# Second query projection moved behind the second weighted sum, with masked queries made one head group at a time

### What does this kernel compute?

```python
TOPK, NUM_HEADS, B, N, S, D = 10, 16, 8, 224, 750, 512     # x (8, 224, 512), ctx_1024 (8, 750, 512), f32
scores = jnp.einsum('bnd,d->bn', x, score_w[0]) + score_b[0]
_, topk_idx = jax.lax.top_k(scores, TOPK)
sparse_hidden = jnp.take_along_axis(x, topk_idx[:, :, None], axis=1)
Wq, Wk, Wv = jnp.split(in_proj_w, 3, axis=0)
bq, bk, bv = jnp.split(in_proj_b, 3)
q = (sparse_hidden @ Wq.T + bq).reshape(B, TOPK, H, dh).transpose(0, 2, 1, 3)
k = (ctx_1024 @ Wk.T + bk).reshape(B, -1, H, dh).transpose(0, 2, 1, 3)
v = (ctx_1024 @ Wv.T + bv).reshape(B, -1, H, dh).transpose(0, 2, 1, 3)
logits = jnp.einsum('bhqd,bhkd->bhqk', q, k) / np.sqrt(dh)
attn = jax.nn.softmax(logits, axis=-1)
o = jnp.einsum('bhqk,bhkd->bhqd', attn, v).transpose(0, 2, 1, 3).reshape(B, TOPK, D)
return x.at[jnp.arange(B)[:, None], topk_idx].set(o @ out_w.T + out_b)
```

### What was edited?

`transpose_picked` moves three multiplications later in the second `weigh` (from the 18th place to the 21st), and `project_queries(1)` moves from the 21st place to behind that stage. For batches 2 to 7 VectorE had run, for each half, one addition of the bias into `q_sb` and one multiplication by the head mask into `q_diag`. It now runs one fused instruction for each `e`, straight from PSUM to a new tile `q_pairs` whose order is head, batch, query, and only after all four the two additions into `q_sb`, which the key bias needs. `fold_pairs` no longer waits for all masked queries: in its first step it waits for each `e` by itself. It reads the new tile through a rearranged view.

```diff
--- before.py
+++ after.py
@@ -111,8 +111,8 @@
         row_idx = sb("row_idx", [BQ, 1], U32)
         picked = sb("picked", [BQ, D])
         picked_T = [sb(f"picked_T{g}", [P, DT, b1 * TOPK]) for g, (b0, b1) in enumerate(GROUPS)]
-        q_diag = [sb(f"q_diag{g}", [P, DT, b1 - b0, HPT, TOPK])
-                  for g, (b0, b1) in enumerate(GROUPS)]
+        q_diag = [sb("q_diag0", [P, DT, FIRST, HPT, TOPK])]
+        q_pairs = sb("q_pairs", [P, DT, HPT, GROUPS[1][1] - GROUPS[1][0], TOPK])
         q_sb = [sb(f"q_sb{g}", [P, DT, b1 - b0, TOPK]) for g, (b0, b1) in enumerate(GROUPS)]
         qk = sb("qk", [P, B, QK_STEPS, HQ])
         key_heads = sb("key_heads", [P, DT, QUAD])
@@ -180,7 +180,7 @@
         parts_done = [sem(f"parts_done{t}") for t in range(DT)]
         gathered = sem("gathered")
         picked_T_ps, picked_T_done = [[sem(f"{name}{g}") for g in range(2)] for name in ("picked_T_ps", "picked_T_done")]
-        q_ps, q_biased, q_done = sem("q_ps"), sem("q_biased"), sem("q_done")
+        q_ps, q_biased, q_done, pair_q_done = sem("q_ps"), sem("q_biased"), sem("q_done"), sem("pair_q_done")
         qk_ps, qk_done = sem("qk_ps"), sem("qk_done")
         pair_done, low_copied, high_copied = sem("pair_done"), sem("low_copied"), sem("high_copied")
         first_logits, logits_done, max_step, shift_spread, shift_done = sem("first_logits"), sem("logits_done"), sem("max_step"), sem("shift_spread"), sem("shift_done")
@@ -533,6 +533,28 @@
                         head_mask[:, :].unsqueeze(1).unsqueeze(3).broadcast_to([P, 2 * nb, HPT, TOPK]), ALU.mult)\
                         .then_inc(q_done, 1)
 
+            def spread_pairs():
+                b0, b1 = GROUPS[1]
+                nb = b1 - b0
+                for e in range(DT):
+                    dve.wait_ge(q_ps, 3 + e // 2)
+                    nc.vector.scalar_tensor_tensor(
+                        out=q_pairs[:, e, :, :, :].rearrange("p h b q -> p h (b q)"),
+                        in0=query_ps[1][e // 2][:, (e % 2) * nb * TOPK:(e % 2 + 1) * nb * TOPK]
+                        .unsqueeze(1).broadcast_to([P, HPT, nb * TOPK]),
+                        scalar=bias_sb[:, 0, e:e + 1],
+                        in1=head_mask[:, :].unsqueeze(2).broadcast_to([P, HPT, nb * TOPK]), op0=ALU.add, op1=ALU.mult)\
+                        .then_inc(pair_q_done, 1)
+
+            def keep_queries():
+                b0, b1 = GROUPS[1]
+                nb = b1 - b0
+                for half in range(2):
+                    es = slice(2 * half, 2 * half + 2)
+                    nc.vector.tensor_tensor(
+                        q_sb[1][:, es, :, :], query_ps[1][half][:, 0:2 * nb * TOPK].rearrange("p (t b q) -> p t b q", t=2, b=nb),
+                        bias_sb[:, 0, es].unsqueeze(2).unsqueeze(3).broadcast_to([P, 2, nb, TOPK]), ALU.add).then_inc(q_biased, 1)
+
             def copy_pairs():
                 b0, b1 = GROUPS[1]
                 for step in range(QK_STEPS):
@@ -699,7 +721,8 @@
             move_idx()
             sum_probs(0, 0)
             sum_probs(1, 1)
-            spread_queries(1)
+            spread_pairs()
+            keep_queries()
             copy_pairs()
             spread_key_dot(1)
             for b in range(2, B):
@@ -803,7 +826,6 @@
 
             def fold_pairs():
                 w = HPT // 2 * TOPK * (GROUPS[1][1] - GROUPS[1][0])
-                pe.wait_ge(q_done, 4)
                 pe.wait_ge(shifted, 2 * GROUPS[0][1])
                 for step in range(QK_STEPS):
                     if step >= 2:
@@ -813,11 +835,13 @@
                         pe.wait_ge(mix_out[0], GROUPS[0][1])
                         pe.wait_ge(mix_out[1], GROUPS[0][1])
                     for e in range(DT):
+                        if step == 0:
+                            pe.wait_ge(pair_q_done, e + 1)
                         for r in range(2):
                             rows = slice(r * P // 2, (r + 1) * P // 2)
                             last = nc.tensor.matmul(pair_ps[step % 2][r][:, e * w:(e + 1) * w],
                                                     wk_sb[rows, e, step * P:(step + 1) * P],
-                                                    q_diag[1][rows, e, :, 2 * r:2 * r + 2, :],
+                                                    q_pairs[rows, e, 2 * r:2 * r + 2, :, :].rearrange("p h b q -> p b h q"),
                                                     start=True, stop=True)
                     last.then_inc(pair_done, 1)
 
@@ -947,7 +971,8 @@
             pe.wait_ge(key_rows_done, DT)
             logits_by_step(1, 1, [], {})
             weigh_by_part()
-            weigh(1, 1, {18: transpose_picked, 21: lambda: project_queries(1)})
+            weigh(1, 1, {21: transpose_picked})
+            project_queries(1)
             fold_pairs()
             dot_key_bias(1)
             logits_by_step(2, 0, [low_copied, high_copied], {})
```

### What did one profiled run look like?

How to read it: one execution, slowest core, us unless ns; L and a number is a source line. 1 busy time by engine, 2 the same in 40 slices (tenths; PEclk the granted TensorE clock), 3 DMA queues, 4 the chain that set the end, 5 groups by cost and what they waited for, 6 DMA issues and landing times.

```text
span 138.7 us, 3144 instructions
## 1 busy us (share of the span) xinstructions
PE 132.0 (95%) x1314; PEld 125.6 (91%) x1314; DVE 91.7 (66%) x252; ACT 27.0 (19%) x59; POOL 10.9 (8%) x36
## 2 busy tenths in 40 slices
PE   6889999999998999999999999999999999999990
PEld 3168999999997899999999999999999999999970
DVE  4596697898993676487872565177228799875160
ACT  5132400070511250012140041004101400131120
POOL 7710000260030000000000000000000000000002
PEclk9999999999999999999999999999999999999999
DMA  3999999999614999799999897998795093000001
GB/s 68 405 427 416 409 405 405 414 443 428 268 40 129 425 426 419 291 343 316 395 379 294 319 438 224 318 409 308 240 285 217 5 322 131 0 0 5 0 5 50
DMA packets 7293, 37.52 MB, mean 270 GB/s; under 512 B 1040, under 2 KB 1040, under 8 KB 5104
## 3 DMA queue, kind: packets, MB, share of 16 engines
q1 hardware_dynamic: 6864, 37.00, 70.6%
q0 software_dynamic: 128, 0.33, 0.8%
q10 hardware_dynamic: 288, 0.01, 0.1%
HBM read 33.50 MB, written 3.83 MB: 269 GB/s over the span
## 4 chain that ended last, share of the span: by engine, by line
PE 63%; DVE 14%; DMA 13%; SPq 4%; issue 4%; POOLq 1%; POOL 0%; DVEq 0%
PE mix_ps L899 29%; PE logits_ps L862 24%; DMA x_sb<-x_lines_dram 11%; PE logits_ps L846 5%; DVE product L442 3%; DMA picked<-x_dram,row_idx 2%; DVE col_max L569 2%; SPq L220 2%; PE logits_ps L818 2%; DVE probs L603 1%; PE mix_ps L818 1%; SPq L209 1%; DVE q_diag L530 1%; POOLq L62 1%; PE logits_ps L784 1%
## 5 line engine op out<-in xcount | busy, mean ns | idle before, releaser
L899 PE MATMUL mix_ps<-probs,ctx_r 125*128 125x160 f32 x336 | 47.2, 300 | 0.0
L899 PEld LDWEIGHTS mix_ps<-probs,ctx_r 125*128 125x128 f32 x336 | 46.0, 190 | 0.3 <-issue 0.2
L862 PE MATMUL logits_ps<-qk,ctx_c 128*125 128x160 f32 x240 | 33.4, 299 | 0.0
L862 PEld LDWEIGHTS logits_ps<-qk,ctx_c 128*125 128x125 f32 x240 | 32.9, 188 | 0.0
L569 DVE TENSOR_REDUCE col_max<-logits_ps 125x160 f32<-125x480 f32 x16 | 10.1, 653 | 16.6 <-PE logits_ps L862 13.7
L846 PE MATMUL logits_ps<-qk,ctx_c 128*125 128x160 f32 x144 | 20.1, 300 | 0.0
L846 PEld LDWEIGHTS logits_ps<-qk,ctx_c 128*125 128x125 f32 x144 | 19.6, 188 | 0.1
L388 ACT ACTIVATE mix<-mix_ps 128x320 f32<-128x320 f32 x16 | 7.0, 440 | 62.7 <-PE mix_ps L899 57.7
L610 DVE TENSOR_REDUCE prob_sum<-probs 125x160 f32<-125x960 f32 x8 | 14.6, 1829 | 4.5 <-ACT probs L378 4.4
L378 ACT ACTIVATE probs<-probs 125x480 f32<-125x480 f32 x16 | 9.3, 602 | 25.3 <-DVE probs L603 25.3
L442 DVE CUSTOM_DVE_ANT_0 product<-x_sb,score_w_sb 112x513 f32<-112x513 f32 x14 | 10.0, 761 | 2.4 <-DMA x_sb<-x_lines_dram 2.4
(11 more groups left out here) (137 smaller groups left out, 100.0 us busy)
## 6 DMA issues: line engine op xcount, KB each, us to landing
ctx_r<-ctx_rows_dram SPq DMA_DIRECT2D x7, 1536.0 KB, 10.2
ctx_c<-ctx_cols_dram SPq DMA_DIRECT2D x6, 1500.0 KB, 8.9
x_sb<-x_lines_dram SPq DMA_DIRECT2D x8, 520.0 KB, 13.0
out_dram<-x_sb SPq DMA_DIRECT2D x8, 448.0 KB, 9.7
ctx_r<-ctx_rows_dram SPq DMA_DIRECT2D x3, 512.0 KB, 15.5
ctx_c<-ctx_cols_dram SPq DMA_DIRECT2D x2, 750.0 KB, 14.4
ctx_c<-ctx_cols_dram SPq DMA_DIRECT2D x4, 375.0 KB, 15.1
wq_sb<-wq_dram SPq DMA_DIRECT2D x1, 1024.0 KB, 8.0
```

The source lines that it names most:

```text
L862: last = nc.tensor.matmul(logits_ps[n][0:S_P, t // BANK_T, (t % BANK_T) * HQ:(t % BANK_T + 1) * HQ], ctx_c[n][:, f, t, :], qk[:, b, f, :], ...
L899: last = nc.tensor.matmul(mix_ps[half][:, f * HQ:(f + 1) * HQ], ctx_r[n][0:S_P, t, c:c + P], probs[n][:, t, :], start=(t == 0), stop=(t == ...
```

### What were the times without the change?

| what | before |
|---|---|
| time, median of 3 runs | 140.95 us (140.5 to 141.01) |
| the profiled execution's own time | 140.47 us |
| its span | 138.7 us |
| PE busy | 132.0 us (95%) |
| PE weight loads busy | 125.6 us (91%) |
| VectorE busy | 91.7 us (66%) |
| ScalarE busy | 27.0 us (19%) |
| granted TensorE clock | 1.0 in every slice |
| one stage of `logits` or `weigh` in the chain of waits | 6.52 us for 48 records |
| chain of waits from 51.16 us to 131.2 us | TensorE alone, L846 to L912 |

### What happened to the run time?

The kernel now needs 0.6% less time.

The changed kernel takes 139.62 us (median of 15 runs, 139.36 to 140.18), the kernel before 140.53 us (15 runs, 140.16 to 141.01). The ratio is 0.994, with a 95% interval of 0.9927 to 0.9954: faster by 0.65 to 1.03 us. Measured again on another occasion it was 139.5 against 140.45 us, ratio 0.9925 (0.9906 to 0.9944).

A forecast was written before the change was run, and what follows sets the result against it. The prediction took TensorE to bound the kernel, pausing only 0.52 us before the transposes and about 0.3 us before the fold. An earlier third fold step gave 140.95 - 0.5, some 140.4 us, range 139.9 to 141.0.

The forecast's parts named there:

- an earlier fold: Fold on TensorE: first step ends near 47.4 us instead of 48.0, third starts near 48.3 instead of 48.84.
- The time before is 140.95 us: Whole kernel before the change: 140.95 us, from which the gain of 0.5 us was subtracted.
- The transposes start near 42.6, behind the landing: TensorE: three multiplications of 0.27 us run ahead of the transposes, which start near 42.6 us; gathered rows land at 42.4.
- Two pauses bound the gain: TensorE: the change wins at most its pauses, 0.52 us before the transposes and about 0.3 us before the fold.
- The two additions hold back the first copy: VectorE: two additions of 0.28 us precede its first copy, starting near 47.55 us; the third fold step waits for it.
- A fused instruction takes about 0.40 us: VectorE masks: a fused instruction of 240 elements takes about 0.40 us; the four end near 45.5, 45.9, 46.4 and 46.9.
- The feared 0.66 us: VectorE masks, strongest contrary case: a fused instruction with two broadcast PSUM operands takes 0.66 us, making the time 141.4 us.
- It should reach the end: Stages behind the third fold step: TensorE back to back, transfers keep a margin, so the 0.5 us reaches the end.

### Why was the prediction right in its direction and too small in its size?

The prediction gave 140.4 us with a range of 139.9 to 141.0 and a gain of 0.5 us; measured were 139.62 us and 0.9 us (0.65 to 1.03). It put 0.57 on a change within 0.5% and 0.34 on a faster one; the ratio of 0.994 is just over that bound. The mechanism that it forecast, an earlier fold, is the one that worked. Two terms of its sum were wrong in size, and they carry most of the miss: the time that it subtracted from, too high by 0.42 us, and a delay of the transposes by 0.2 us that did not exist.

**The main cause.** The gain is the first fold step run beside VectorE's masks, with nothing else queued on TensorE between projection and fold, and with three multiplications of the weighted sum run in the wait for the gathered rows instead of behind it. The fold starts 2.02 us behind the projection's start instead of 3.16 us; its first two steps give 0.34 us back, and 0.80 us reach the first logits of batch 2 (8.67 us down to 7.87 us, counted from the transposes). Neither the order nor the masks does it alone. With the new order and the old masks the ratio was 1.0004 and the stretch 8.67 us; with the new masks in the old order 0.9993 and 8.54 us; with only the transposes put back three places 1.0003 and 8.69 us; with one wait for all masks in place of the wait for each group 1.0005 and 8.55 us; with the old masks in the new order and a wait for each half 0.996 and 8.22 us.

**"The time before is 140.95 us": the first step that failed, 0.42 us.** The prediction subtracted its gain from the median of three runs; over 15 runs the kernel before takes 140.53 us. This accounts for 0.42 us of the miss of 0.78 us. The execution whose trace it read took 140.47 us, and from there its gain of 0.54 us (third fold step at 48.3 instead of 48.84) would have given 139.93 us. As a gain, the measured 0.91 us lies inside what its range allowed, 140.95 - 139.9 = 1.05 us.

**"The transposes start near 42.6, behind the landing": the second step that failed, 0.2 us.** The prediction took the pause before the transposes as 0.52 us, the idle time of the multiplications, and let the three multiplications moved into it push the transposes 0.2 us later than before; with 0.27 us for each, its own terms give even 0.3. The weight loads, which follow each other without a gap, were idle for longer in the same trace: 0.77 us ahead of 42.42 us. Three multiplications are six loads, 0.82 us (36 take 4.92 us), and only 0.05 us stands over. In the trace of the full change the loads were still idle for 0.32 us, and the transposes start at 42.14 us, 0.04 us behind the landing. The three multiplications are hidden whole. With the transposes put back three places the price of those multiplications shows: 2.10 us from transposes to projection instead of 1.28, and a ratio of 1.0003.

**"Two pauses bound the gain": the number fits by luck.** The prediction said that the change can win no more than TensorE's pauses of 0.52 us before the transposes and 0.3 us before the fold. Their sum of 0.8 us is what was gained, but it is made otherwise. Between the starts of projection and fold 1.14 us went: about 0.82 us of multiplications that no longer stand there and the wait of 0.31 us. Then 0.34 us came back, as the first fold step waits for masks in between. Read from the loads the two pauses were 0.77 + 0.31 = 1.08 us. The two also hang together, which the prediction did not say. With the order alone the idle time only moved: 0.26 us were left before the transposes and 1.08 us stood before the fold, and the time was that of before. What runs in the first pause counts only when the chain behind it (projection, masks, fold) is shortened as well.

**"The two additions hold back the first copy": wrong, 0.1 us.** The prediction had VectorE's first copy start 3.70 us behind the projection's start, held by two additions of 0.28 us, and the third fold step 4.45 us behind it. Measured were 46.99 - 43.42 = 3.57 us for the copy, which waited 0.21 us for TensorE and not for the additions, and 47.76 - 43.42 = 4.34 us for the third step. The two additions took 0.46 us together. The Trainium skill, page "VectorE: DVE Perf Modes", section "Two Vector instructions with no wait between them", has a rule by which some of the instructions that follow each other without a wait are held until every earlier one has finished, and the others are not. The trace agrees that these are not held: the two additions of 0.27 us each take 0.46 us, and the first starts at 46.32 us, before the last fused instruction ends at 46.40.

**"A fused instruction takes about 0.40 us": 0.464 us, without effect.** The row it was read from is a multiplication of the same width, 0.398 us. The Trainium skill, page "VectorE: DVE Perf Modes", section "The TRN2 errata — SBUF-src ops pay a fixed extra latency per instruction" has a formula for the f32 addition of two tensors whose estimate for 240 elements is 0.407 us; the plain multiplications agree with it (0.398 us) and the fused instruction lies 0.06 us above. Overlap made up for it: two of them take 0.84 us, and the four ended 2.98 us behind the projection's start, forecast 3.05. The feared 0.66 us, which would have made the kernel slower, did not occur.

**What is left of the miss.** From the level of 140.53 us, the stretch's 0.80 us give 139.73 us, and 139.62 was measured. The remaining 0.11 us is within the noise: 0.80 us lies inside the interval of the measured gain, and the start of the transposes moves by more, between 42.01 and 42.77 us in eight profiled executions, while the stretch behind the first logits was 87.60 to 87.69 us long in all of them. In seven of the eight the chain of waits leads from the transposes back to the load of `x_sb` from `x_lines`, and they start 20.68 to 20.82 us behind its landing, which lay between 21.29 and 21.73 us. Why that landing moves was not looked into. The gain isn't made by it: the stretch is counted from the transposes.

**"It should reach the end": right.** From the first logits of batch 2 to the projection of the values near the end the chain of waits is TensorE alone, and the 0.80 us reach the end but for 0.08 us (87.61 us from those logits to the end of the span before, 87.69 us after).

### What carries over to other kernels?

When two engines work in turn on a chain, look for what the second could start with the first part of the first one's result, and keep its queue empty at that point: here the place of filler work alone was worth nothing, the finer masks and waits alone 0.13 us, and both together 0.80 us. Filler belongs in the wait that no rearrangement can shorten (here a gather's landing), not behind it. Measure such a chain from its last fixed event to the next saturated stage; that length repeated to 0.01 us in two traces of the same kernel, where its whole time varied by 0.8 us. And subtract a gain that was read from a trace from that execution's own time.

### What did the runs show of the hardware?

- VectorE instructions that don't wait for the one in front overlap: two additions of 0.27 us take 0.46 us. The fused ones, with a wait between them that was already met, come in pairs that take 0.84 us for two of 0.464 us; between the pairs the engine stands for some 0.1 us, and the third starts 0.94 us behind the first, about half of the projection's 1.95 us of loads, so that the wait for its second half explains the gap (1.78 us for all four). Where a multiplication used the result of an addition of 0.28 us and waited for it, the two started 0.32 us apart (44.90 and 45.22 us in the kernel before).
- The fused addition and multiplication of 128x240 f32 from PSUM took 0.464 us, against 0.398 us for a plain multiplication of 32x240, also from PSUM. What makes the difference was not tried.
- TensorE showed 0.17 us of issue between the weighted sum's 128-column loads and the projection's 64-column loads in all eight traces, and again before the fold in the one trace where the weighted sum stood there and nothing else was waited for. The second weighted sum, whose loads have the same form as those ahead of it, starts behind 0.19 us of issue. What causes either was not tried.
